# Layer 0: SyncE starts the operand loads of a batch's first pair at the end of the batch before, and two orders are swapped

### Which function is being tuned?

```python
m = sigmoid(einsum('bchw,nc->bnhw', x, Wsp) + bsp)      # one gate map per head
mg = (adaptive_avg_pool2d(m, 7, 7) > 0.5)               # the grid's mask
mask = mg[..., ih[:, None], iw[None, :]]
cw = sigmoid(relu(x.mean((2, 3)) @ Wse1.T + bse1) @ Wse2.T + bse2)
xf = (x * cw[:, :, None, None]).reshape(B, C, N).transpose(0, 2, 1)
Q, K, V = (heads_split(xf @ W.T + b) for W, b in ((Wq, bq), (Wk, bk), (Wv, bv)))
scores = einsum('bhnd,bhmd->bhnm', Q, K) / d ** 0.5
bias = (1.0 - mf[:, :, :, None] * mf[:, :, None, :]) * NEG   # mf: the mask by pixel
attn = einsum('bhnm,bhmd->bhnd', softmax(scores + bias), V)
y = layernorm(xf + (attn @ Wo.T + bo), gamma, beta)
```

### What does the change do?

On SyncE the wait on `t_ps`, the load of the keys' second half and the loads of the next pair's operands move into `begin_pair`. For step 0 of the `full` and `last` bodies it is called at the end of step 31 of the body before, ahead of the loop's branch. In step 8 of the loop's body the `grid` transfers, which were issued at the end of step 7, follow those loads; in `first` they stay in step 7. On GpSimd, `total(mb, 2)` in step 11 follows the first `collect` of the step instead of leading it.

```diff
+                def begin_pair(kind, mb, s):
+                    if not (kind == "first" and s == 0):
+                        wait(sp, t_ps, mb * 2 * S + 2 * S + 2 * s)
+                        load_second_keys(s // NT, 1)
+                    first_operands(kind, mb, s)
+
                 def step(kind, mb, s):
...
-                    if t == 0 and not (kind == "first" and s == 0):
-                        wait(sp, t_ps, mb * 2 * S + 2 * S + 2 * s)
-                        load_second_keys(u, 1)
-                    if t == 0 and not late:
-                        first_operands(kind, mb, s)
+                    if t == 0 and s and not late:
+                        begin_pair(kind, mb, s)
+                    if kind == "full" and s == 8:
+                        spread_gate(mb + 2)
...
                     if t == 0 and late:
-                        first_operands(kind, mb, s)
+                        begin_pair(kind, mb, s)
...
-                        if s == 7:
+                        if s == 7 and kind == "first":
                             spread_gate(mb + 2)
...
+                    if s == S - 1 and kind != "last":
+                        begin_pair("full", mb + 1, 0)
...
                     if kind != "first":
-                        if s - 9 in range(UNITS) and (s - 9) % CC:
+                        if s - 9 in range(UNITS) and (s - 9) % CC and s != 11:
                             total(mb, s - 9)
...
                     collect(kind, mb, s, 0)
+                    if kind != "first" and s == 11:
+                        total(mb, 2)
```

### What does the profiler show before the change?

How to read it: one execution, slowest core, us unless ns; L and a number is a source line. 1 busy time by engine, 2 the same in 40 slices (tenths; PEclk the granted TensorE clock), 3 DMA queues, 4 the chain that set the end, 5 groups by cost and what they waited for, 6 DMA issues and landing times. The chain is left out here.

```text
span 3944.0 us, 49352 instructions
## 1 busy us (share of the span) xinstructions
PE 3674.5 (93%) x14816; PEld 2140.7 (54%) x14816; DVE 2094.4 (53%) x2730; ACT 1949.0 (49%) x2831; POOL 1925.9 (49%) x1047
## 2 busy tenths in 40 slices
PE   4889999999999999999999757899999999999997
PEld 3546555556565465565565324455555555555554
DVE  4454452543534543534534213677777686868676
ACT  1234444454453444453453532665657575757564
POOL 0366687687686785786876960022213130303030
PEclk8999999999999999999999977999999999999998
DMA  6254535444464554355353214336454554646352
GB/s 209 85 151 140 168 104 153 148 128 144 130 177 120 138 161 139 120 160 157 104 152 118 56 41 125 96 99 179 116 169 127 152 151 133 187 109 202 96 157 78
DMA packets 249877, 530.40 MB, mean 134 GB/s; under 512 B 45008, under 2 KB 50768, under 8 KB 247536
## 3 DMA queue, kind: packets, MB, share of 16 engines
q1 hardware_dynamic: 249584, 526.81, 45.3%
HBM read 326.65 MB, written 115.34 MB: 112 GB/s over the span
## 5 line engine op out<-in xcount | busy, mean ns | idle before, releaser
L1292 POOL TENSOR_TENSOR zacc<-zacc,prob 128x1024 f32<-128x1024 f32 x448 | 1072.2, 2397 | 295.0 <-ACT prob L856 294.2
L856 ACT ACTIVATE prob<-ps_t 128x1024 f32<-128x1024 f32 x512 | 524.9, 1025 | 1043.0 <-PE ps_o L691 515.9
L1151 DVE TENSOR_REDUCE nmax<-ps_s 128x1 f32<-128x1024 f32 x512 | 626.0, 1223 | 776.9 <-PE ps_s L675 776.2
L1864 ACT ACTIVATE prob<-ps_s,nmax 128x1024 f32<-128x1024 f32 x512 | 569.6, 1113 | 504.8 <-DVE nmax L1993 502.1
L1993 DVE TENSOR_REDUCE nmax<-ps_s 128x1 f32<-128x1024 f32 x512 | 602.0, 1217 | 228.8 <-PE ps_s L1695 214.3
L1707 PE MATMUL ps_o<-prob,vs 128*64 128x512 f32 x2048 | 500.0, 609 | 5.0 <-DVE vs L2004 4.4
L691 PE MATMUL ps_o<-prob,vt 128*64 128x512 f32 x2048 | 500.5, 610 | 1.1 <-ACT prob L856 1.1
L656 PE MATMUL ps_t<-qa,ka 128*128 128x512 f32 x1024 | 458.2, 448 | 37.5 <-ACT prob L856 28.5
L675 PE MATMUL ps_s<-ka,qa 128*128 128x512 f32 x1024 | 359.0, 432 | 65.6 <-DMA ka<-mask_rows 43.3
L657 PE MATMUL ps_t<-qb,kb 70*128 70x512 f32 x1024 | 408.4, 399 | 0.0
L2174 POOL TENSOR_TENSOR al<-stage,ah 128x1024 fp32r<-128x1024 f32 x32 | 76.1, 2377 | 603.5 <-ACT ah L1912 603.5
(11 more groups left out here) (227 smaller groups left out, 5311.1 us busy)
## 6 DMA issues: line engine op xcount, KB each, us to landing
wm<-split_weights SPq DMA_DIRECT2D x114, 512.0 KB, 4.4
split_queries_keys<-sh SPq DMA_DIRECT2D x128, 256.0 KB, 2.0
split_queries_keys<-sl SPq DMA_DIRECT2D x128, 256.0 KB, 2.2
wqk<-split_qk_weights SPq DMA_DIRECT2D x60, 512.0 KB, 4.3
xraw<-in_x SPq DMA_DIRECT2D x8, 2048.0 KB, 7.9
qa<-split_queries_keys SPq DMA_DIRECT2D x32, 512.0 KB
ka<-split_queries_keys SPq DMA_DIRECT2D x32, 512.0 KB
qb<-split_queries_keys SPq DMA_DIRECT2D x32, 512.0 KB
```

The source lines that it names most:

```text
L856: act.activation(prob[SLOT[i]][:], ps_t[:], ACT.Exp).then_inc(exp_ok, 1)
L1151: dve.tensor_reduce(nmax[:, at:at + 1], ps_s[:], AX_X, ALU.max, negate=True).then_inc(max_ok, 1)
L1292: pool.tensor_tensor(zacc[j][:], zacc[j][:], prob[SLOT[2 * s + j]][:], ALU.add).then_inc(zacc_ok, 1)
L1864: act.activation(prob[SLOT[i + j]][:], ps_s[j][:], ACT.Exp, bias=nmax[:, n:n + 1], accum_out=zsum[:, n:n + 1]).then_inc(exp_ok, 1)
```

### How fast was the old version?

| what | value |
|---|---|
| device time, median of 3 runs | 3952.72 us (3947.85 to 3954.12) |
| the profiled execution: its own time, its span | 3946.14 us, 3944.0 us |
| TensorE matmul busy, whole span | 3674.5 us, 93% |
| VectorE, ScalarE, GpSimd busy | 53%, 49%, 49% |
| mean granted TensorE clock | 0.973 |
| TensorE waits for `ka<-mask_rows`, 120 to 2230 us | 33.8 us in 16 waits, the longest 5.6 us |
| the same in step 1, six starts of a batch from 666 us on | 2.7, 2.6, 2.5, 2.5, 2.4, 1.1 us |
| the same in step 9, four batches read (440 to 1317 us) | 1.2, 1.9, 1.7, 1.8 us |

### Faster or slower?

The kernel needs nearly the same time, 0.34% more.

| | before | after |
|---|---|---|
| device time, median, measured side by side | 3952.72 us | 3964.67 us |
| ratio after to before | | 1.0034, interval 1.0022 to 1.0045 |
| span of the profiled execution | 3944.0 us | 3964.7 us |

The change made the kernel slower by about 13 us (0.0034 x 3952.72). One of the seven executions of the kernel before took 11825.12 us, and the ratio leaves it out.

The account below looks back on a forecast made before the run. The prediction took TensorE to bound layer 0, held up at the changed places by operand data. Its terms, 5 + 4 + 7 + 6 = 22 us, less 2 us for waits that move elsewhere, gave 3933 us, range 3921 to 3947 us.

Parts of the forecast that it names:

- The total behind the collection: Step 11, GpSimd's total(mb, 2) after the first collect: claimed off the path, since TensorE waits there for VectorE; 0 us.
- The rival to the other side: Grid lands after VectorE's second maximum, delaying searches 4 us a batch: loses 24 against 9, 3968 us; slower by over 0.2%: 0.06.
- The grid's move out of the way of the operands: Step 8: operands land 1.2 us earlier in each of six batches, 7 us; low clock mostly goes, 6 us.
- the early start: Batch start: loads issued earlier give 6 x 0.8, about 5 us; clock's fall avoided at half of five starts, 4 us.

### Why was the prediction wrong?

Forecast were 3933 us, 22 us of gain less 2. Measured were 3964.67 us against 3952.72 us before, ratio 1.0034. The main cause is the reorder on GpSimd: by itself it made the kernel before slower by 20 us, from 3951.5 to 3971.79, while the two moves on SyncE without it, which the whole forecast gain rested on, made it faster by 16 us, to 3935.65. A batch has 32 steps, and a pass of the loop is one batch.

**The step that failed: "The total behind the collection is off the path, since TensorE waits there for VectorE: 0."** This is the move of `total(mb, 2)` behind the first `collect` of step 11. The premise was right and the conclusion was not. TensorE does wait there for VectorE's row maximum, and VectorE was itself being held by GpSimd. In step 11 VectorE has two operations of 8 x 28 elements, which take 0.15 to 0.17 us each when GpSimd stands still. When GpSimd is in one of its additions of 2.4 us, they end with that addition. In the kernel before, one of the two was held so, for 2.15 us; GpSimd then stood 2.3 us waiting for the total's input, and the second ran in that gap. With the total behind the collection GpSimd takes a third addition straight away, and the second small operation takes 2.40 us as well. It ended 0.03 us behind the addition in five of the six passes; in the first it just got in, and the seven copies behind it were held instead, 2.64 us for 0.67. TensorE's wait in step 11 grew from 1.7 us to 3.9 us in five passes and 3.7 us in the first. Step 11 grew by 4.3 us, more than the wait's 2.2 us, and the granted clock after the longer wait shows where the rest is from: in the pass at 670 us it is 0.59 and 0.55 in the four microseconds behind it, where before it stayed at 1.00. The low clock followed this wait in all six passes of the changed kernel and in none before.

Three kernels show this cause. The reorder alone made the kernel before slower, 3971.79 against 3951.5 us. Taken out of the change, it left 3935.65 us. Kept, with the first collection of step 11 held until VectorE's small operations had made the mask, the kernel took 3936.28 us. The small operations took 4.5 us together in the two slow kernels (but for the first pass of the changed one) and 2.2 us in the fast ones.

**The rival to the other side** (3968 us) came within 4 us of the measured time, by luck: it had 4 us a batch of delay in the searches, but from another source, the grid's four transfers landing too late behind the operands. With all of SyncE's moves and the old order on GpSimd the kernel was faster than before by 16 us, so the grid's later landing did no such harm.

**The grid's move out of the way of the operands** (in step 8 its four transfers are issued behind the operand loads), forecast at 7 us directly and 6 us by the clock, 13 together, measured 13.7 us, both with the early start in: 3949.31 us without it and 3935.65 us with it. The sum was right; how it is made up is not shown to be. In the traces of these two kernels the operands' wait in step 9 went from a mean of 2.1 us to 1.2 us, not to the 0.7 us that was forecast, and with the same orders on SyncE it was 1.7 us in the changed kernel, hardly less than the 1.8 us of before.

**The early start** (the loads of a batch's first pair issued ahead of SyncE's branch) was forecast at 9 us; alone it took 3949.31 us against 3951.5, 2 us less and no more than the measurement's uncertainty. It was mis-sized twice. First, the scores that ended at 664.29 us in the trace of before are the next batch's first ones; those that SyncE waits for ended at 661.8 us there, 3.7 us ahead of its first load and not 1.2. In the changed kernel the loads went out at 663.01 us, just as those scores ended (662.99), and the search's wait of 2.4 to 2.7 us in step 1 vanished. Second, the loads now ran while ScalarE was at its own branch. The table load behind that branch came 1.3 us later against ScalarE's last exponential, TensorE waited for the exponential in place of the operands, and the clock fell there instead of behind the search. That the loads delay ScalarE is likely but not shown apart from the early start itself. Steps 31, 0 and 1 together became 0.9 us shorter with the early start alone, 5 us in six passes, which was not seen in the median; in its profiled execution, 11 us above that median, steps 9 and 11 were 1.0 and 0.9 us longer than before, with more time at the low clock.

**The parts do not add up exactly.** SyncE's part alone gives -16 us and the reorder alone +20 us, which makes +4 us, while the whole change gives +12 to +13 us. The reorder put on top of SyncE's part costs 29 us (3964.67 less 3935.65), 22 us of it in step 11 and 6 us in step 9 by the traces. The low clock is part of it. In the loop, the records of the granted clock hold 31 us at 0.50 before, 31 us with SyncE's part alone and with the collection held back, 58 us with the reorder alone and in the whole change, but 58 us with the early start alone too, which was not slower than before. Half speed for 27 us more costs at most 14 us, by my estimate. Which wait brings a fall depends on more than its length: waits of 1.7 us in step 11 had one after them in some passes and none in others. So a part of each difference, some microseconds, is not ours to assign.

### What carries over to other kernels?

When the critical engine waits for VectorE, read what GpSimd does at that moment before calling a reorder on GpSimd free: look for VectorE operations whose duration is far above that of their twins and whose ends coincide with GpSimd's. A stall of GpSimd can be the gap that VectorE's small operations live from, and a wait put in on purpose can be worth more than filling it. For a transfer issued ahead of a branch, ask which other engine crosses its own branch at that time.

### What did the runs show of the hardware?

VectorE's `tensor_scalar` on 8 x 28 elements took 0.15 to 0.17 us with GpSimd still and 2.14 to 2.41 us beside its additions, ending within 0.05 us of them. Of two in a row the first waited for the rest of one addition (2.15 us) and the second for the whole of the next (2.40 us), which had begun by the time that the first ended: 4.5 us for two. The seven `tensor_reduce` on `cells` just ahead took 0.77 us in all with GpSimd adding at the time, as they did with GpSimd still, and were not held. The Trainium skill, in "SBUF — State Buffer", section "Who interferes with whom", says that VectorE and GpSimd share one pair of ports under an exclusive lock, which `tensor_scalar` can need and `tensor_reduce` on trn2 never does. Its section "SBUF: two separate sides" says that of two that need the pair the one that starts first has it for its whole instruction and the other is blocked. The trace agrees, with `tensor_scalar` ending 0.03 us behind GpSimd's additions and `tensor_reduce` unchanged.

ScalarE's idle time ahead of the table load behind its loop's branch was 3.5 us on average (17.3 us in five) in the kernel before, where the DMA share over these stretches was 0.50 to 0.56, and 4.7 us (23.7 us in five) in the changed kernel, where it was 0.99 to 1.05. The Trainium skill, in "Runtime: NRT & Kernel Launch", section "Instruction fetch mechanics", says that a taken branch can force a fetch of the target's page by DMA before the engine goes on; the trace fits this: the idle time is there in all five passes behind a branch back and is 0.02 us at the loop's entry and behind its end, and a transfer of 16384 bytes of the kind that the trace calls instruction begins in each of the five and is not found within 0.5 us ahead of the other two table loads. From its start to the table load it was 1.4 us on average before and 2.2 us in the changed kernel, while the operands moved. That this transfer is ScalarE's is not shown.
